# Expert-choice layers as one block, counted by triangular products, with the gates ahead of the loads in the queue

### What is the reference?

```python
x = x + 0.5 * expert_choice(ln(x))   # a: each expert takes its 65 best of 256 tokens
x = x + attention0(ln(x))            # b
x = x + 0.5 * expert_choice(ln(x))   # c: same weights as a
x = x + 0.5 * token_choice(ln(x))    # d: top 2 of 8 experts and a shared one
x = x + attention1_and_mlp(ln(x))    # e
x = x + 0.5 * token_choice(ln(x))    # f: same weights as d

def expert_choice(x):
    scores = softmax(x @ router_w.T, axis=-1)
    gate_vals, sel_idx = top_k(swap(scores), 65)     # ties: the earlier token
    y = gelu(x[sel_idx] @ w1 + b1) @ w2 + b2
    return zeros.at[sel_idx].add(y * gate_vals[..., None])
```

### What was edited?

The three blocks of an expert-choice layer become one. Counting along a row becomes products with three constant 128 x 128 matrices (upper triangle, ones, lower triangle); GpSimd's rest of xn goes to VectorE; between rounds TensorE multiplies constants; x is awaited in two halves; the splits of the last two experts' weights move into the loop over experts. In token choice the 20 loads and one stack of weights move behind the first two rows of gates, and each row of gates comes as two transfers. At the end of a stage semaphores are cleared and given back a stage later, without a second barrier of all engines.

```diff
 class Names.close:
         if self.sems:
-            self.nc.clear_and_free_semaphores(self.sems)
-            self.nc.all_engine_barrier(sem_only=True)
+            if self.has_block:
+                for sem in RETIRED:
+                    self.nc.release_semaphore(sem)
+                RETIRED[:] = []
+            RETIRED.extend(self.sems)
...
+                    self.nc.gpsimd.sem_clear(range(first, a + 1))
 def token_choice, SyncE:
-                sp.dma_start(wide[r % 2][:, :, :].rearrange("p u w -> p (u w)"), gate_rows[r:r + 1, :].to_broadcast([P, UNITS * UW])).then_inc(s_wide[r % 2], 16)
+                for i in range(UNITS):
+                    sp.dma_start(wide[r % 2][:, i, :], gate_rows[r:r + 1, i * UW:(i + 1) * UW].to_broadcast([P, UW])).then_inc(s_wide[r % 2][i], 16)
             if first_time:
                 load_stack(sp, S, 2)
-                for dst, src, done in loads:
-                    sp.dma_start(dst, src).then_inc(done, 16)
-                load_stack(sp, S, 3)
...
                 widen_gates(r)
+                if first_time and r == 1:
+                    load_stack(sp, S, 3)
+                    for dst, src, done in loads:
+                        sp.dma_start(dst, src).then_inc(done, 16)
-def normalise_and_route(...)   # block 1
-def gates_expert_choice(...)   # block 2
-def chosen_ffn(...)            # block 3
+def expert_choice(nc, tag, T, W, ahead, pool_first=None, loads=(), late_loads=(), start=None):
 VectorE:
+                dve.wait_ge(s_xhi, u + 1)
+                dve.tensor_tensor(T["xn_lo"][:, ts, :], xn[:, ts, :], T["xn_hi"][:, ts, :].bitcast(F32), ALU.subtract).then_inc(s_xlo, 1)
...
+            for r in range(ROUNDS + 1):
+                left = wk if r else ps_rows
+                dve.max(m8[:, :], left[:, :]).then_inc(s_round, 1)
+                dve.wait_ge(s_round, r + 1)
+                if r < ROUNDS:
+                    chain(dve.match_replace(wk[:, :], m8[:, :], left[:, :], -1.0))
+            dve.wait_ge(s_thr, 1)
+            dve.tensor_tensor(mask[:, 0, :, :], by_row, least, ALU.is_gt).then_inc(s_mask, 1)
+            dve.tensor_tensor(mask[:, 1, :, :], by_row, least, ALU.is_equal).then_inc(s_mask, 1)
+            dve.wait_ge(s_mask, 2)
+            dve.wait_ge(s_cnt, 1)
+            dve.scalar_tensor_tensor(rows[0], ps_cnt[:, 0, :, :], float(CAP), equal, ALU.is_le, ALU.mult).then_inc(s_place, 1)
+            chain(dve.tensor_scalar(rows[1], ps_cnt[:, 0, :, :], float(CAP), None, ALU.min))
...
+            dve.tensor_tensor(rows[2], above, rows[0], ALU.add).then_inc(s_place, 1)
+            chain(dve.tensor_tensor(rows[1], rows[1], ps_cnt[:, 1, :, :], ALU.subtract))
...
+            chain(dve.tensor_tensor(rows[1], rows[1], rows[2], ALU.mult))
 TensorE:
+            def warm_with_counts(count):
+                for _ in range(count):
+                    pe.matmul(ps_warm[:, 0:3 * P], T["count"][:, ALL, :], T["count"][:, :, :].rearrange("p k w -> p (k w)"), start=True, stop=True)
+            def count():
+                pe.wait_ge(s_mask, 1)
+                pe.matmul(ps_cnt[:, 1, :, :], stack[:, AFTER, :], above, start=True, stop=False, skip_group_check=True)
+                pe.matmul(ps_cnt[:, 1, 0, :], stack[:, ALL, :], above[:, 1, :], start=False, stop=True, skip_group_check=True)
+                for c in range(CH):
+                    pe.matmul(ps_cnt[:, 0, :, :], stack[:, ALL, :], above[:, c, :].unsqueeze(1).to_broadcast([P, CH, ROWS]), start=c == 0, stop=False, skip_group_check=True)
+                pe.wait_ge(s_mask, 2)
+                pe.matmul(ps_cnt[:, 0, 1, :], stack[:, ALL, :], equal[:, 0, :], start=False, stop=False, skip_group_check=True)
+                pe.matmul(ps_cnt[:, 0, :, :], stack[:, UPTO, :], equal, start=False, stop=True, skip_group_check=True).then_inc(s_cnt, 1)
...
+            if warm:                 # not in layer a
+                keep_warm(pe, T, ps_warm, 8)
...
+            for r in range(3, ROUNDS + 1):
+                pe.wait_ge(s_round, r)
+                warm_with_counts(3)
+            pe.wait_ge(s_round, ROUNDS + 1)
+            pe.transpose(ps_thr, m8[:, (CAP - 1) % 8:(CAP - 1) % 8 + 1].to_broadcast([ROWS, P]), ident[0:ROWS, 0:ROWS]).then_inc(s_thr, 1)
+            warm_with_counts(2)
+            count()
+            warm_with_counts(5)
 ScalarE and GpSimd, in the loop over experts:
+                if step < len(late_split):
+                    split_rounded(act, ahead["buffers"], late_split[step])
...
+                if e < len(late_split):
+                    split_rest(pool, ahead["buffers"], late_split[e])
```

More of the change, by code:

```diff
@@ L137, in close @@
         if self.sems:
-            self.nc.clear_and_free_semaphores(self.sems)
-            self.nc.all_engine_barrier(sem_only=True)
+            if self.has_block:
[3 more added lines that the diff above has]
+            RETIRED.extend(self.sems)
+            nums = sorted(sem.num for sem in self.sems)
+            first = nums[0]
+            for a, b in zip(nums, nums[1:] + [None]):
+                if b != a + 1:
+                    self.nc.gpsimd.sem_clear(range(first, a + 1))
+                    first = b
 def layernorm_stats(dve, T, st, tmp, s_stats, s_var, ts=slice(0, TILES), earlier=0):
@@ L268, in top2_gates @@
     dve.tensor_tensor(gate, key[:, :, :], lg[:, :, :], ALU.mult).then_inc(s_gates, 1)
[L271 to L352, removed]
-                chain(dve.tensor_scalar(wk[:, g, :], sT[:, g, :], thr, 0.0, ALU.is_gt, ALU.add, accum_out=cnt[:, g, 0:1]))
-                chain(dve.tensor_scalar(eq[:, g, :], sT[:, g, :], thr, None, ALU.is_equal))
-                chain(dve.tensor_scalar(cnt[:, g, 1:2], cnt[:, g, 0:1], -1.0, float(CAP), ALU.mult, ALU.add))
-                chain(dve.tensor_tensor_scan(cum[:, g, :], one[:, g, :], eq[:, g, :], 0.0, ALU.mult, ALU.add))
-                chain(dve.scalar_tensor_tensor(eq[:, g, :], cum[:, g, :], cnt[:, g, 1:2], eq[:, g, :], ALU.is_le, ALU.mult))
-                chain(dve.tensor_tensor(wk[:, g, :], wk[:, g, :], eq[:, g, :], ALU.add))
-            for g in range(NG):
-                ins = dve.tensor_tensor_scan(cum[:, g, :], one[:, g, :], wk[:, g, :], 0.0, ALU.mult, ALU.add)
-            chain(ins)
-            chain(dve.tensor_tensor(cum[:, :, :], cum[:, :, :], wk[:, :, :], ALU.mult))
-            chain(dve.tensor_scalar(cum[:, :, :], cum[:, :, :], -1.0, None, ALU.add))
-            dve.scalar_tensor_tensor(wk[:, :, :], wk[:, :, :], 0.5, sT[:, :, :], ALU.mult, ALU.mult).then_inc(s_g, 1)
-            dve.wait_ge(s_back, 1)
-            for rows, out in ((ps_g, gates), (ps_c, T["slots"])):
-                v = out[:, :, :].rearrange("p (b c) e -> p b c e", c=CH)
-                for g in range(NG):
-                    for c in range(CH):
-                        dve.tensor_copy(v[:, g * GB:(g + 1) * GB, c, :],
-                                        rows[:, g, c, :].rearrange("p (b e) -> p b e", e=E))
@@ L462, in token_choice @@
         s_c, s_in, s_out, s_gates = (n.sem(k) for k in ("chain", "shifted", "exp_done", "gates_ready"))
-        s_turn, s_gT, s_wide = n.sem("gates_turned"), n.sem("gates_stored"), [n.sem(f"gates_wide{b}") for b in range(2)]
+        s_turn, s_gT, s_wide = n.sem("gates_turned"), n.sem("gates_stored"), [[n.sem(f"gates_wide{b}{i}") for i in range(UNITS)] for b in range(2)]
         s_rows = n.sem("gates_in_memory")
@@ L1353, in _ @@
                         second(u - 1)
-def chosen_ffn(nc, tag, T, W, split_here, pool_first=None, loads=()):
-    x, ident, slots, gates = T["x"], T["ident"], T["slots"], T["gates"]
+def expert_choice(nc, tag, T, W, ahead, pool_first=None, loads=(), late_loads=(), start=None):
+    x, ident, mean, rstd = T["x"], T["ident"], T["mean"], T["rstd"]
     EB = E // 2
+    ROWS = BATCH * E
+    ROUNDS = (CAP - 1) // 8
+    UPTO, ALL, AFTER = range(3)
+    warm = not start
+    late_split = [e for e in ahead["choosing"] if e in ahead["gathering"]]
     NW = BATCH * CAP
@@ L1371, in chosen_ffn @@
         n = Names(nc, ctx, tag)
+        xn = n.sb("xn", [P, TILES, D])
+        T = dict(T, xn=xn, xn_hi=n.sb("xn_hi", [P, TILES, D], F32R), xn_lo=n.sb("xn_lo", [P, TILES, D], F32R))
+        st, tmp = n.sb("st", [P, TILES, 6]), n.sb("tmp", [P, 2, TILES])
+        red = n.sb("red", [P, 2, TILES])
+        score, slots, gates, chosen, tied = (n.sb(k, [P, TILES, E]) for k in ("score", "slots", "gates", "chosen", "tied"))
+        mask = n.sb("mask", [P, 2, CH, ROWS], F32R)
+        m8 = n.sb("m8", [ROWS, 8])
         at = n.sb("at", [P, BATCH, CH, E, CAP], F32R)
@@ L1388, in chosen_ffn @@
         oT = h[:, 0, :, :].rearrange("p c w -> p (c w)")
+        xT = h[:, 0, :, :].rearrange("p c w -> p (c w)")[:, 0:TILES * P].rearrange("p (u w) -> p u w", u=UNITS)
+        ps_x, ps_warm, ps_l = ps_h[:, 0:UNITS, :], ps_h[:, 3, :], ps_yt[:, 0, 0:TILES * E].rearrange("p (t e) -> p t e", e=E)
```

(174 more changed lines are left out.)

31 lines of the change are left out of this document (19 added, 12 removed).

### Where does the old version spend its time?

One profiled execution on the slowest core, in us unless ns is written; L12 is line 12 of the kernel. 1 busy time (PEld: TensorE's weight loads), 2 busy tenths in 40 slices (PEclk: granted clock), 3 DMA queues, 4 the chain that ended last, 5 costly groups with the idle time before them and its releaser, 6 DMA issues. The chain is left out here.

```text
span 686.9 us, 10095 instructions; the slowest of 8 cores (682.1 to 686.9 us)
## 1 busy us (share of the span) xinstructions
PE 552.7 (80%) x3504; PEld 457.0 (67%) x3504; DVE 492.5 (72%) x1144; ACT 375.0 (55%) x562; POOL 145.0 (21%) x133
## 2 busy tenths in 40 slices
PE   0219988899963299795699997799997669999996
PEld 0218976677732299674578885688885557778885
DVE  5684877667735848671899996767672977798885
ACT  2334742667641167462678773466664225777774
POOL 4465547010002035310720002300000521000000
PEclk9999997999985589889699999999999788999999
DMA  6521000111000000043232200010100000211001
GB/s 148 155 77 43 1 1 5 27 32 32 17 1 0 1 1 1 1 112 103 77 93 92 78 14 1 15 33 24 25 16 1 0 1 0 83 43 62 31 31 31
DMA packets 25480, 25.99 MB, mean 38 GB/s; under 512 B 3807, under 2 KB 20723, under 8 KB 25430
## 3 DMA queue, kind: packets, MB, share of 16 engines
q1 hardware_dynamic: 25430, 25.34, 12.7%
HBM read 21.08 MB, written 0.59 MB: 32 GB/s over the span
## 5 line engine op out<-in xcount | busy, mean ns | idle before, releaser
L805 DVE CUSTOM_DVE_ANT_0 ec_sums<-ec_ps_s,k_within 128x256 f32<-128x256 f32 x128 | 48.2, 420 | 21.9 <-PE ec_ps_s L935 21.8
L799 DVE TENSOR_REDUCE b_mx<-b_ps_s 128x2 f32<-128x512 f32 x64 | 43.1, 687 | 18.4 <-PE b_ps_s L935 18.3
L1096 ACT ACTIVATE ec_pT<-ec_ps_t 128x512 f32<-128x512 f32 x64 | 38.1, 598 | 29.1 <-PE ec_ps_t L957 28.0
L1096 ACT ACTIVATE b_pT<-b_ps_t 128x512 f32<-128x512 f32 x64 | 37.9, 597 | 21.2 <-PE b_ps_t L948 20.5
L600 ACT ACTIVATE d_hh<-d_h 128x1024 fp32r<-128x1024 f32 x36 | 37.2, 1056 | 18.4 <-DVE d_h L645 18.3
L590 ACT ACTIVATE f_h<-f_ps_h 128x1024 f32<-128x1024 f32 x36 | 36.6, 1027 | 16.4 <-PE f_ps_h L422 16.3
L590 ACT ACTIVATE d_h<-d_ps_h 128x1024 f32<-128x1024 f32 x36 | 36.5, 1026 | 15.1 <-PE d_ps_h L422 15.1
L600 ACT ACTIVATE f_hh<-f_h 128x1024 fp32r<-128x1024 f32 x36 | 38.0, 1061 | 7.0 <-DVE f_h L645 6.8
L420 PE MATMUL d_ps_y<-d_hh,k_stack_hi 128*128 128x512 f32 x72 | 29.7, 412 | 13.2 <-DVE d_hl L654 13.2
L654 DVE TENSOR_TENSOR d_hl<-d_h,d_hh 128x1024 fp32r<-128x1024 f32 x32 | 38.9, 1248 | 0.3
L654 DVE TENSOR_TENSOR f_hl<-f_h,f_hh 128x1024 fp32r<-128x1024 f32 x32 | 38.8, 1221 | 0.1
(11 more groups left out here) (510 smaller groups left out, 1760.2 us busy)
## 6 DMA issues: line engine op xcount, KB each, us to landing
k_rawstack<-in_L_ffn_w SPq DMA_DIRECT2D x12, 256.0 KB, 4.0
k_rawstack<-in_L_ffn_routed_up SPq DMA_DIRECT2D x8, 256.0 KB, 3.4
k_rawstack<-in_L_ffn_routed_down SPq DMA_DIRECT2D x8, 256.0 KB, 3.9
d_gates_wide<-gate_rows SPq DMA_DIRECT2D x4, 512.0 KB, 3.7
d_xT<-gate_rows SPq DMA_DIRECT2D x4, 512.0 KB, 3.8
f_gates_wide<-gate_rows SPq DMA_DIRECT2D x4, 512.0 KB, 3.5
f_xT<-gate_rows SPq DMA_DIRECT2D x4, 512.0 KB, 3.7
b_kz<-b_ks SPq DMA_DIRECT2D x28, 64.0 KB, 2.0
```

The lines of the kernel that those rows point to most:

```text
L799: ins = dve.tensor_reduce(mx[:, u, :], ps_s[:, head % 2, :, :], AX.X, ALU.max)
L805: ins = dve.tensor_tensor_reduce(sums[:, head % 2, c, :], ps_s[:, head % 2, c, :], dist["within"][:, c, :], 1.0, LOWEST, ALU.add, ALU.max, ...
L1096: act.activation(pT[:, head % (QUADS * HG), :, :], ps_t[:, head % 2, :, :], ACT.Exp, scale=SM_SCALE).then_inc(sem["probs"], 1)
```

### How long did it take before?

| what | us |
|---|---|
| time, median of 3 runs (687.42 to 690.48) | 689.36 |
| the profiled execution: time / span of its slowest core | 688.64 / 686.9 |
| busy: PE / DVE / ACT / POOL | 552.7 / 492.5 / 375.0 / 145.0 |
| layer a: first VectorE step / first places / first gathered tokens stored | 6.40 / 43.55 / 49.20 |
| layer c: first VectorE step / xn done / softmax begins / row of scores copied | 203.93 / 209.87 / 215.48 / 219.67 |
| layer c: one softmax product beside GpSimd's rest of xn, 215.3 to 218.7 | 1.83 |
| layer d: gates done / turned and stored for the queue / first gating | 305.5 / 309.3 / 326.79 |
| span by stage: a 0 to 102, b to 203, c to 290, d to about 440, e to about 570, f to the end | 686.9 |

### Did it help?

Run time went down by 2.4%.

| | before | after |
|---|---|---|
| median of 4 runs, us | 689.92 (687.42 to 690.63) | 672.31 (671.07 to 674.53) |
| ratio, 95% interval | 1 | 0.9755 (0.9718 to 0.9791) |
| span of the slowest core in the profile, us | 686.9 | 670.4 |
| busy PE / DVE / ACT / POOL, us | 552.7 / 492.5 / 375.0 / 145.0 | 568.0 / 487.0 / 375.1 / 134.5 |

The account below looks back on a forecast made before the run. No engine was taken as full: two chains of short VectorE steps choosing tokens and a transfer behind a queue were to bound the kernel. Gains of 10 + 12 + 6 + 1 + 2 = 31 us gave 658 us, between 645 and 671.

Parts of the forecast that it names:

- the queue of the first token choice: First token choice: without the 13.53 us stall the first gating begins about 318 instead of 326.79; net 6 us gained.
- the 4 us: First token choice: the twenty loads, now ahead of the third expert's gates, may hold them some 4 us.
- The second expert-choice layer: Shorter tail, dropped copies and barrier, and TensorE's clock kept up: 3, about 4 and 3 us, together 10 us.
- The new tail: Second expert-choice layer, last MAX8 to first place: an estimated 3.5 us instead of 6.5, so 3 us go.
- The way to the softmax: Second expert-choice layer, part of the stretch ahead of the tail, where dropped copies, barrier and GpSimd collision give about 4 us.
- the constant products: Second expert-choice layer: they keep TensorE's clock up, at 0.50 in choosing and 0.74 in gathering before; worth about 3 us.
- The first layer: First expert-choice layer: shorter tail and places, two of GpSimd's splits later, x awaited by halves; 12 us gained.
- strongest way to a slower kernel: Loads hold third gates for 25 us of issue, clock falls, earlier splits slow VectorE's first-layer steps; about 695 us; slower 0.02.
- Halves of gate rows and second barriers: Last layer: half a gate row lands about 1 us sooner; six stage ends without a second barrier give 2 us.

### Why was the prediction wrong?

The direction was right; 658 us was forecast, in 645 to 671, and 672.31 was measured.

- **The failed step: the queue of the first token choice.** The forecast saw the first expert's gates behind a stall of 13.53 us in the queue, took the stall for a cost of standing behind twenty loads, and gave the new order a net 6 us: 8 and 2 gained, 4 lost at the third expert's gates. Half of it came true: the first wait fell from 14.13 to 2.72 us. The term that failed is the 4 us. The third expert's gates were waited for 12.93 us and the clock fell to 0.50 behind that wait, so the stage gained 1.0 us. The stall belonged to two loads of 83 rows, 415 KB together, that kept about one of the 16 transfer engines busy (DMA share 0.06, 26 GB/s), and the change moved them with the rest from ahead of the first gates to ahead of the third. With nothing changed but that they are issued as 80 and 3 rows, the changed kernel took 658.87 us instead of 672.31 and the stage 129.6 us instead of 141.9; the kernel before, with this edit alone, took 677.77 us, 1.7% less. With the edit made, the changed kernel took 658.91 us with the old order of the queue and 658.87 with the new. The trace of before had the clue: a load of 0.5 KB whose issue takes 13.53 us is waiting for somebody else, and the DMA share of that stretch was 0.08. The Trainium skill, "DMA: Bandwidth & Descriptors", section "Why a DMA increments its semaphore by 16 and not by 1", says that a transfer is spread over the largest number of engines, up to 16, that divides its slowest dimension on both sides. By that 83 rows, a prime number, go to one engine, and 80 to sixteen; the trace agrees for the 83 rows, with the share of 0.06.
- **The second expert-choice layer: 10 forecast, 7.4 measured.** The new tail was sized rightly (3.5 us forecast, 3.03 measured instead of 6.5). Between softmax and first round 2.4 us went. Two terms were too large. The way to the softmax did not get shorter (11.55 and 11.62 us), since what the dropped copy and barrier gave was spent on constant products in front of the routing. And the constant products were to keep TensorE's clock up and so give back 3 us in the gathering, which shortened by 0.9. Without any constant product the kernel took 672.48 us instead of 672.31: the way to the softmax fell by 1.3 us, and the gathering rose by 1.5. TensorE stood at 0.50 from 201 to 217 us, while the tokens were chosen, though it was busy for 11.95 of these 16.
- **The first layer: 12 forecast, 9.5 measured.** Up to the end of the gathering it gained 14.7 us on the slowest cores (63.48 to 48.79), more than forecast. Some 5 us went back in the loop over experts: beside the two splits that were moved there on GpSimd, VectorE's first two steps took 5.00 and 4.52 us instead of 1.31 and 1.01. With the splits put ahead of the loop these steps took 1.31 and 1.01 again and the places 10.97 instead of 6.54. The forecast counted what the move gave to the places, and not what it took from the loop. The Trainium skill, "Advanced Engine Details and Errata", section "VectorE Performance Modes", says that VectorE's second port to SBUF is shared with GpSimd, so that GpSimd's instructions and those of VectorE that use two ports block each other. The trace agrees as to the steps beside a split, if these use two ports, which no row here shows; beside GpSimd's spreading of tokens the same steps kept 1.31 and 1.01 us. What the forecast named as its strongest way to a slower kernel came true here in part: splits on GpSimd held two of the new short steps ahead of the places, which took 1.31 and 2.41 us instead of 0.23. It did so in the queue as well, where the third expert's gates were held and the clock fell; but together this did not outweigh the gains.
- **Halves of gate rows and second barriers: 1 and 2 us.** In the last layer the wait for the first gates fell from 2.7 to 1.8 us, and the stage by 0.5. VectorE's idle time between the blocks fell from 0.8 to 0.3 us at b, from 1.44 to 0.88 at c and from 1.2 to 0.3 at d. Both were sized about right; the barriers' share lies within the stages above, and was counted beside them in the forecast, which is another part of the miss.

In the mean over the cores 19.0 us came of the forecast 31 (17.6 in the time, which is that of the slowest core). The 12.0 that are missing are 5.0 in the queue, 2.6 and 2.5 in the two layers, 0.5 in the last layer and the 2 of the barriers, less 0.6 that the two attention stages gained.

**The main cause of the 2.45%** is the shorter chain from layernorm to places in the two expert-choice layers: their stages fell by 9.5 and 7.4 us of 19.0 in the mean over the cores. From a layer's first VectorE step to its first place 7.6 us went in the first layer and 6.4 in the second: 7.1 of these 14.0 between the last MAX8 and the places, where counting by products stands in for scans along the row, 4.8 between softmax and first MAX8, 2.1 ahead of the softmax. In the first layer 2.4 more came from starting earlier, and what its places and gathering gained (3.9) its loop over experts gave back (4.4). With the order of the queue put back as before, the rest of the change took 673.05 us, and with the constant products left out 672.48, so neither of these two parts carries it. With the two loads of 83 rows issued as 80 and 3 in both kernels the change took 677.77 to 658.87 us, and the two stages fell from 101.8 to 93.7 and from 86.4 to 78.0 us, so the gain does not hang on the stall either. How it divides between counting by products, the rests moved to VectorE, the barriers within a layer and the earlier start is read from the traces; no run puts one of these back alone.

### What carries over to other kernels?

When an issue in a queue takes many times its usual length, ask what is in flight before moving anything: the DMA share and GB/s of that stretch tell a queue held by one slow transfer from one held by the number of transfers, and a slow transfer that is moved takes its stall along. A move of work to an engine beside the critical one is to be priced at both ends, where it leaves and where it lands. Products that only keep the clock up have a price too where they stand in front of real ones.

### What did the runs show of the hardware?

- Two loads of 83 rows, 415 KB, moved at 26 to 31 GB/s with a DMA share of 0.06 to 0.08 and held the issue of the following loads for 10.71 and 13.53 us; as 80 and 3 rows the longest issue behind them was 2.90 us.
- The granted clock stayed at 0.50 through 16 us in which TensorE was busy for 11.95 us, and it stood at 0.99 in the 2.6 us that followed.
- A step of 128x64 values on VectorE, 0.23 us elsewhere, took up to 2.41 us beside a split of weights on GpSimd (2.34 us). Beside GpSimd's spreading of tokens a step of 128x1040 values kept its 1.31 us.
